# A two-layer gated attention block: the second attention taken batch by batch

### What does this kernel compute?

```python
q = (query @ Wq).reshape(b, sq, NUM_HEADS, HEAD_DIM).transpose(0, 2, 1, 3)
k = (key @ Wk).reshape(b, sk, NUM_KV_HEADS, HEAD_DIM).transpose(0, 2, 1, 3)
v = (value @ Wv).reshape(b, sk, NUM_KV_HEADS, HEAD_DIM).transpose(0, 2, 1, 3)
k = jnp.repeat(k, rep, axis=1)
v = jnp.repeat(v, rep, axis=1)
scores = jnp.einsum('bhqd,bhkd->bhqk', q, k) * scale
probs = jax.nn.softmax(scores, axis=-1)
out = jnp.einsum('bhqk,bhkd->bhqd', probs, v)
out = out.transpose(0, 2, 1, 3).reshape(b, sq, DIM)
return out @ Wo
```

### What does the change do?

- The order of units becomes batch by batch, 8 key heads each. Scores are taken for two heads at a time as one product of 256 columns: 96 rows of the contraction hold the high and low parts of keys and queries for two heads, so that one product does the work of the three passes. Queries go out to DRAM and come back in this layout; keys are read straight from `k1_rows`.
- The value products swap operands: the transposed probabilities are stationary, and 17 columns move, the 16 of the value and one of ones, which gives the sum of the exponentials. The separate sum reduction and the division on GpSimd go; the division is made on the results, 16 heads at a time.
- The copies of transposed probabilities alternate between ScalarE and VectorE.
- Transpose, splitting, output projection, addition and statistics of a batch are done inside the units of the next batch, in PSUM bank `extra`; scores have three banks instead of four. The norm takes batches in two halves of four; the first half is placed inside the units of the later batches.
- The hardware loop is replaced by straight code. The first norm of the earlier feed-forward part uses the same class, with four tiles of space instead of eight.

The diff, without removed lines of the rewritten function (they stand above), semaphore declarations and repeated edits:

```diff
--- before.py
+++ after.py
@@ -107,7 +107,7 @@
-        M.k1_dram = nc.dram_tensor("k1_dram", [2, KV1, 2, DH1, TOK], F32, kind="Internal").ap()
+        M.q_rows = nc.dram_tensor("q_rows", [2, D, TOK], F32, kind="Internal").ap()
...
@@ -618,9 +617,6 @@
-            for part in range(2):
-                for twice in range(2):
-                    sp.dma_start(M.k1_dram[part, :, twice, :, :], M.k1_rows[part]).then_inc(s_ktwice, 16)
...
@@ -1068,151 +1063,168 @@
 def attention1_phase(nc, M, sb, sem, wo1, gq, gs, gz, nibble_shift):
+    UNITS = NB * KV1
+    ROWS = 2 * 3 * DH1
+    VW = DH1 + 1
+    LAG_T, LAG_V = 3, 4
+    rows16 = lambda a, part: slice((3 * a + part) * DH1, (3 * a + part + 1) * DH1)
+        kd = sb("kd", [P, 2, KV1, 2, S], F32R, local)
+        qs = sb("qs", [P, 2, 2 * KV1, S], F32R, local)
+        prob = sb("prob1", [P, 4, HALF], F32, local)
+        probT = sb("probT1", [P, 2, HALF], F32, local)
+        attn = sb("attn1", [P, 2, D], F32, local)
+        aT_hi = sb("aT_hi", [P, KT, S], F32R, local)
+        aT_lo = sb("aT_lo", [P, KT, S], F32R, local)
+        xn = sb("xn1", [P, QUAD, D], F32, local)
+        vones = sb("vones", [P, NB, KV1, VW], F32, local)
+        rec = sb("rec1", [P, 2, QUAD * REP1], F32, local)
+        ln = HalfNorm(M, sem, "f1_ln", xn)
+        by_k = lambda bank: bank[:, :].rearrange("p (k s) -> p k s", k=KT)
+        by_head = lambda bank: bank[:, 0:QUAD * REP1 * VW].rearrange("p (h e) -> p h e", e=VW)
+        extra = M.pj[3]
+        at_step = lambda c: NB * c + 12
+        out_steps = lambda c: (NB * c + 14, NB * c + 15)
+        acc_step = lambda c: NB * c + 16
+        ln_step = lambda t: NB * (t + 4) + 17
+        LN_EARLY = 3
+        STEPS = NB * (NB - 1) + 17
+        ln_bank = lambda t: extra if t < LN_EARLY else M.pj[t % 3]
+        wo_steps = [2 + k for k in range(KT)]
...
         @block.sync
         def _(sp):
+            def load_keys(b):
+                for a in range(2):
+                    for part, src in enumerate((0, 1, 0)):
+                        sp.dma_start(kd[rows16(a, part), b % 2, :, a, :].bitcast(F32),
+                                     M.k1_rows[src].rearrange("j d t -> d j t")[:, :, tile(b)]).then_inc(s_in[b % 2], 16)
+            def load_queries(b):
+                for a in range(2):
+                    for part, src in enumerate((0, 0, 1)):
+                        sp.dma_start(qs[rows16(a, part), b % 2, :, :].bitcast(F32),
+                                     M.q_rows[src].rearrange("(u a d) t -> a d u t", a=2, d=DH1)[a][:, :, tile(b)]).then_inc(s_in[b % 2], 16)
+            def store_queries(j):
+                for t in range(KT):
+                    n = KT * j + t
+                    sp.wait_ge(s_qhi, n + 1)
+                    sp.dma_start(M.q_rows[0][t * P:(t + 1) * P, half(j)], q_hi[:, t, half(j)].bitcast(F32)).then_inc(s_qout[j], 16)
+                    sp.wait_ge(s_qlo, n + 1)
+                    sp.dma_start(M.q_rows[1][t * P:(t + 1) * P, half(j)], q_lo[:, t, half(j)].bitcast(F32)).then_inc(s_qout[j], 16)
+            for b in range(2):
+                sp.wait_ge(s_zero, b + 1)
+                load_keys(b)
+            store_queries(0)
+            sp.wait_ge(s_qout[0], 16 * 2 * KT)
+            load_queries(0)
+            load_queries(1)
             for k in range(KT):
                 sp.wait_ge(s_w_lo, k + 1)
+                sp.wait_ge(s_proj, 2 * KT)
                 sp.dma_start(M.w_raw[:, k, :], wo1[:, k, :]).then_inc(M.s_wraw[k], 16)
+            store_queries(1)
             sp.dma_start(M.shift[:, :], nibble_shift).then_inc(M.s_shift, 16)
+            for b in range(2, NB):
+                if b == 4:
+                    sp.wait_ge(s_qout[1], 16 * 2 * KT)
+                    for u in range(3):
+                        load_gptq(sp, (M.raw_first, M.scale_first, M.zeros_first), M.s_first_in[u], gq, gs, M.zp, 0, u)
+                sp.wait_ge(s_score, NB * (b - 1))
+                load_keys(b)
+                load_queries(b)
         @block.gpsimd
         def _(pool):
+            for i in range(2):
+                pool.memset(kd[:, i, :, :, :].rearrange("p j a k -> p (j a k)").bitcast(F32), 0.0).then_inc(s_zero, 1)
+            pool.memset(vones[:, :, :, :], 1.0).then_inc(s_ones, 1)
+            pool.wait_ge(s_ones, 1)
+            pool.tensor_copy(vones[:, :, :, 0:DH1].rearrange("p b j d -> p (b j) d"),
+                             M.v1[:, :, :, :].rearrange("p b j d -> p (b j) d")).then_inc(s_vin, 1)
         @block.scalar
         def _(act):
             for k in range(KT):
                 act.wait_ge(M.s_wraw[k], 16)
                 act.activation(w_hi[:, k, :], M.w_raw[:, k, :], ACT.Copy).then_inc(s_w_hi, 1)
             for n in range(2 * KT):
+                j, t = divmod(n, KT)
                 act.wait_ge(s_proj, n + 1)
+                act.activation(q_hi[:, t, half(j)], M.pj[n % 4][:, :], ACT.Copy, scale=DH1 ** -0.5).then_inc(s_qhi, 1)
+            for n in range(STEPS + 1):
+                if n in wo_steps:
                     k = wo_steps.index(n)
                     act.wait_ge(M.s_wraw[k], 32)
                     act.activation(w_hi[:, k, :], M.w_raw[:, k, :], ACT.Copy).then_inc(s_w_hi, 1)
+                m = n - LAG_T
+                if 0 <= m < UNITS and m % 2 == 0:
+                    act.wait_ge(s_pT, m + 1)
+                    if m >= 2:
+                        act.wait_ge(s_pv, m - 1)
+                    act.activation(probT[:, 0, :], M.tp[0][:, :], ACT.Copy).then_inc(s_pTc[0], 1)
                 if n < UNITS:
+                    act.wait_ge(s_nmax, n + 1)
+                    if n >= 4:
+                        act.wait_ge(s_pT, n - 3)
                     for a in range(REP1):
+                        last = act.activation(prob[:, n % 4, tile(a)], M.pj[n % 3][:, tile(a)], ACT.Exp,
                                               bias=nmax[:, n % 4, a:a + 1])
                     last.then_inc(s_exp, 1)
+                for c in range(NB):
+                    if n == at_step(c):
+                        act.wait_ge(s_at, c + 1)
+                        if c:
+                            act.wait_ge(s_out, c)
+                        act.activation(aT_hi[:, :, :], by_k(extra), ACT.Copy).then_inc(s_ahi, 1)
+                if n == acc_step(QUAD - 1) + 1:
+                    ln.root(act, 0)
+                for t in range(LN_EARLY):
+                    if n == ln_step(t):
+                        ln.high(act, t, ln_bank(t))
+            ln.high(act, LN_EARLY, ln_bank(LN_EARLY))
+            ln.root(act, 1)
+            for t in range(QUAD, NB):
+                ln.high(act, t, ln_bank(t))
         @block.vector
         def _(dve):
@@ -1220,55 +1232,73 @@
             for k in range(KT):
                 split_w(k, k + 1)
             for n in range(2 * KT):
+                j, t = divmod(n, KT)
                 dve.wait_ge(s_qhi, n + 1)
+                dve.scalar_tensor_tensor(q_lo[:, t, half(j)], M.pj[n % 4][:, :], DH1 ** -0.5,
+                                         q_hi[:, t, half(j)], op0=ALU.mult, op1=ALU.subtract).then_inc(s_qlo, 1)
+            def normalize_half(q):
+                c, i = divmod(q, 2)
+                sums, heads = rec[:, i, :], by_head(M.sc[i])
+                dve.wait_ge(s_pv, QUAD * (q + 1))
+                if i == 0 and c >= 2:
+                    dve.wait_ge(s_at, c - 1)
+                dve.reciprocal(sums, heads[:, :, DH1]).then_inc(s_rec, 1)
+                dve.wait_ge(s_rec, q + 1)
+                dve.tensor_tensor(attn[:, c % 2, i * 256:(i + 1) * 256].rearrange("p (h d) -> p h d", d=DH1),
+                                  heads[:, :, 0:DH1], sums.unsqueeze(2).broadcast_to([P, QUAD * REP1, DH1]),
+                                  ALU.mult).then_inc(s_norm, 1)
+            for n in range(STEPS + 1):
+                if n < UNITS:
+                    dve.wait_ge(s_score, n + 1)
+                    scores = M.pj[n % 3][:, :].rearrange("p (a k) -> p a k", a=REP1)
+                    if n >= 4:
+                        dve.wait_ge(s_exp, n - 3)
+                    dve.tensor_reduce(nmax[:, n % 4, :], scores, AX.X, ALU.max, negate=True).then_inc(s_nmax, 1)
+                m = n - LAG_T
+                if 0 <= m < UNITS and m % 2 == 1:
+                    dve.wait_ge(s_pT, m + 1)
+                    if m >= 2:
+                        dve.wait_ge(s_pv, m - 1)
+                    dve.tensor_copy(probT[:, 1, :], M.tp[1][:, :]).then_inc(s_pTc[1], 1)
+                m = n - LAG_V
+                if m >= QUAD and m % QUAD == 0 and m // QUAD <= 2 * NB:
+                    normalize_half(m // QUAD - 1)
+                if n in wo_steps:
                     split_w(wo_steps.index(n), KT + wo_steps.index(n) + 1)
+                for c in range(NB):
+                    if n == at_step(c):
+                        dve.wait_ge(s_ahi, c + 1)
```

(180 more changed lines are left out.)

120 lines of the change are left out of this document (removed).

### Where does the old version spend its time?

The page is one execution under the profiler, slowest core; times in us unless marked ns, Lnnn a source line. Parts: engine busy times, 40 slices in busy tenths (PEclk is TensorE's granted clock), DMA queues, the critical chain, the costliest instruction groups (busy, mean ns, idle before and its releaser), DMA issues. The chain is left out here.

```text
span 1557.7 us, 24646 instructions
## 1 busy us (share of the span) xinstructions
PE 1454.6 (93%) x7373; PEld 1212.8 (78%) x7374; DVE 1135.4 (73%) x1835; ACT 858.2 (55%) x2000; POOL 429.2 (28%) x408
## 2 busy tenths in 40 slices
PE   4779999999999999999999998999978999789998
PEld 3657887887888888888878887888766788578877
DVE  7587898889788887888987146685554888777733
ACT  5277477476676666674764342564324888233221
POOL 4323332333343143143333110000005555043300
PEclk8999999999999999999999999999999999989999
DMA  5411210310302212112112003110004442054201
GB/s 172 162 52 48 89 50 31 103 45 20 114 34 66 68 54 69 52 47 88 44 37 74 1 28 127 55 41 1 1 1 108 100 104 76 1 166 124 65 14 41
DMA packets 66138, 100.17 MB, mean 64 GB/s; under 512 B 8679, under 2 KB 33928, under 8 KB 65928
## 3 DMA queue, kind: packets, MB, share of 16 engines
q1 hardware_dynamic: 58300, 84.26, 17.3%
q0 software_dynamic: 2240, 7.34, 1.8%
q10 hardware_dynamic: 5548, 7.94, 1.4%
HBM read 84.62 MB, written 12.80 MB: 63 GB/s over the span
## 5 line engine op out<-in xcount | busy, mean ns | idle before, releaser
L199 DVE SCALAR_TENSOR_TENSOR ncode<-nsign,ncode 128x512 f32<-128x512 bf16 (+1 forms) x462 | 366.1, 793 | 61.2 <-ACT nsign L736 28.2
L736 ACT ACTIVATE nsign<-nnorm 128x512 bf16<-128x512 f32 x420 | 247.5, 626 | 51.6 <-DVE ncode L199 46.5
L668 POOL CAST qk_hi<-raw_qk 128x512 fp32r<-128x512 f32 x62 | 44.9, 724 | 369.3 <-PE pj L941 355.5
L744 ACT ACTIVATE prob<-prob,nmax 128x128 f32<-128x128 f32 x256 | 99.2, 389 | 50.2 <-DVE nmax L856 50.2
L939 PE MATMUL pj<-v_hi,cT_hi 128*128 128x512 f32 x264 | 104.3, 395 | 7.0 <-ACT V L701 7.0
L939 PE MATMUL pj<-cT_hi,qk_hi 128*128 128x512 f32 x256 | 105.9, 414 | 0.3 <-ACT V L701 0.2
L940 PE MATMUL pj<-v_lo,cT_hi 128*128 128x512 f32 x264 | 103.4, 392 | 0.0
L939 PE MATMUL pj<-xT_hi,qk_hi 128*128 128x512 f32 x256 | 101.3, 396 | 0.5 <-ACT V L701 0.5
L941 PE MATMUL pj<-cT_hi,qk_lo 128*128 128x512 f32 x256 | 101.8, 398 | 0.0
L940 PE MATMUL pj<-cT_lo,qk_hi 128*128 128x512 f32 x256 | 101.8, 397 | 0.0
L941 PE MATMUL pj<-v_hi,cT_lo 128*128 128x512 f32 x256 | 100.1, 391 | 0.0
(11 more groups left out here) (250 smaller groups left out, 3778.9 us busy)
## 6 DMA issues: line engine op xcount, KB each, us to landing
raw_qk<-in_wqk SPq DMA_DIRECT2D x31, 512.0 KB, 4.4
raw_o<-in_wo SPq DMA_DIRECT2D x32, 256.0 KB, 2.7
nraw<-in_nf_src POOLq DMA_DIRECT2D x28, 256.0 KB, 4.1
raw_v<-in_wv SPq DMA_DIRECT2D x28, 256.0 KB, 4.5
nf_dq<-nraw ACTq DMA_DIRECT2D x28, 256.0 KB, 2.8
raw<-nf_dq SPq DMA_DIRECT2D x22, 256.0 KB, 2.9
raw_first<-in_gq SPq DMA_DIRECT2D x18, 256.0 KB, 2.8
k1d_hi<-k_dram SPq DMA_DIRECT2D x32, 128.0 KB, 2.6
```

Of the source, the lines that this page charges most:

```text
L199: return dve.scalar_tensor_tensor(code, sign, float(NF4_CODE[k + 1]), code, op0=ALU.min, op1=ALU.max)
L668: pool.tensor_copy(dst, src).then_inc(s_whi, 1)
L736: act.activation(nsign[:, k % 4, :], nnorm[:, c % 2, :], ACT.Sign, bias=-nf4_threshold(lev)).then_inc(s_nsign, 1)
L744: e = act.activation(prob[:, h % 2, tile(b)], prob[:, h % 2, tile(b)], ACT.Exp, bias=nmax[:, h % 2, b:b + 1], accum_out=rsum[:, h % 2, b:b ...
```

### How long did it take before?

| | before |
|---|---|
| time, median of 3 (us) | 1556.19 (1554.77 to 1556.57) |
| profiled execution (us) | 1559.65, span 1557.7 |
| TensorE busy | 1454.6 us, 93% |
| VectorE busy | 1135.4 us, 73% |
| ScalarE busy | 858.2 us, 55% |
| GpSimd busy | 429.2 us, 28% |
| granted clock, mean | 0.977 |
| moved by DMA | 100.17 MB |

### Faster or slower?

Run time went up by 2.4%.

The changed kernel takes 1594.14 us (1589.56 to 1599.24, 4 runs) against 1556.38 us before (4 runs): a ratio of 1.0239, 95% interval 1.0207 to 1.027, so 38 us slower, where 12 us faster had been forecast. The profiled execution took 1599.24 us, its span is 1597.5 us.

What follows compares the result with a forecast made beforehand. The prediction took TensorE to bound the second attention, with ScalarE and VectorE close behind. Tail -20, units +9 and start +3 gave -8 us; smoother pipelining's 4 made it -12, so 1544 us, between 1530 and 1560.

Steps and rivals of the forecast that it cites:

- the price of the units: Second attention's loop: a unit would take 1.94 us against 1.80, giving back 9 us over 64 units.
- passes of 0.15 us: Rival in the value products: weight loads not hidden, 0.15 us per pass instead of 0.11; with 6 us query stall, 1564 us.
- The value products' pace: In the units: 17 columns move instead of 128, but weight loads keep the eight passes near 0.85 us.
- The tail: After the last value products: 36.2 us of projection and norm shrink to about 16, a gain of 20.
- The work inside the units: Per unit on TensorE: scores fall from 0.55 to 0.25 us; projection adds 0.34 and transposes 0.06.
- the sum: Whole kernel: -20 for the tail, +9 for the units, +3 for the start, together -8 us.
- smoother pipelining: In the units: no loop turns and no GpSimd in the chain should return some 4 us more.
- The start: Before the first scores: queries through DRAM and output weights queued behind them cost perhaps 3 us more.

### Why was the prediction wrong?

**The main cause.** The changed kernel spends 112 us of the units of its second attention (one unit is four query heads of one batch) with TensorE at 1.2 GHz instead of 2.4. The clock falls in or behind waits of TensorE, and the units do not bring it back, because their value products move only 17 columns for each load of 128 stationary ones. In the changed kernel the clock came back only when an output projection with 512-column products had run. With nothing changed but 119 moving columns in place of 17, it was back among plain units and at 1.2 GHz for 21 us instead of 112; the kernel took 1553.76 us instead of 1594.14, and its units 151.3 us instead of 193.0. The kernel before with its value products cut to 17 columns, and nothing else changed, lost the clock behind a wait of 2.63 us that costs the unedited kernel no clock, stayed at 0.50 through all its units and took 1632.02 us.

**The step that failed: the price of the units.** The prediction reckoned 1.94 us per unit from durations of the kernel before, all of them at full clock, and never asked whether the changed units would keep it. It noted that the value products would move 17 columns instead of 128 and treated this as neutral, since the weight load sets the pace. For the pace that was right: at full clock eight passes take 0.81 us with 17 columns, with 119, and in the kernel before where its value window has 128 columns. For the clock it was the decisive difference. At 1.2 GHz a unit takes 2.98 us instead of 1.58, and 112 us of the units ran so.

The way to a slower kernel that the prediction did name, passes of 0.15 us, was not taken: a pass kept 0.10 us. Nor do its terms give its 1564 us: 0.04 us more for eight passes in 64 units and 3 us more of stall on top of 1544 make 1567.5. The chance of 0.12 for slower stood on that mechanism, and the kernel became slower by another.

**What busy means.** TensorE is recorded as busy for every microsecond of 1204 to 1240, its weight loads for 3.5 to 4.0 of every 4 us, and it runs at 1.2 GHz; after the 512-column products of a projection it has 2.4 GHz again, at the same busy share. The Trainium skill, "TensorE: Matmul & The Clock Gate", in "What's actually happening", says that the gate passes a share of the clock pulses that depends on how busy the engine has lately been. The two levels of that section are the two in this trace, but the busy time of a profile is not the activity that keeps the clock here: 4.00 of 4.00 us with the clock at 0.50.

**The value products' pace.** That weight loads keep eight passes near 0.85 us held: the trace has 0.81 / 8 = 0.10 us per pass at full clock, and 1.56 / 8 = 0.20 us at the lower one. The Trainium skill, "TensorE: Matmul & The Clock Gate", in "LDWEIGHTS (loading the stationary operand)", gives the load's time as the number of columns divided by 1.2, in ns, which for 128 columns is an estimate of 107 ns. The trace agrees at full clock; at the lower clock its passes are nearly twice as far apart as that.

**The tail.** Moving projection and norm of all batches but the last into the units was to leave 16 us of 36.2 and gain 20. From the last value product's start the tail went from 36.5 to 17.8 us, a gain of 18.7. This step held, though part of the last projection runs at 1.2 GHz.

**The work inside the units.** The unit was mis-sized in both kernels, and the two errors nearly cancel, which is luck. In the kernel before, 1.80 us is the price of only half of the units. Those of every second key head, whose value window has 64 columns, take 2.11 us:

```profile
1202.17 0.50 PE L1291 MATMUL pj<-k1d_hi,qr 128*128 128x512 f32 x1
...
1203.26 1.09 PE L1314 MATMUL sc<-probT,vwin 128*64 128x128 f32 x8
1204.28 0.50 PE L1291 MATMUL pj<-k1d_hi,qr 128*128 128x512 f32 x1
```

The mean is 1.96. In the changed kernel, with the clock kept by 119 columns, one batch takes 16.96 us on TensorE (start of one batch's transposes at 1216.78, of the next at 1233.74), or 2.12 per unit, where eight units at 1.94 made 15.5 us. Scores take 0.33 us, not 0.25 (0.6 us per batch), the projection 2.94 and not 2.7, and 0.7 us go in waiting for the division just ahead of the transposes. So a unit costs 0.16 us more than before, and the sum had 0.14.

What the sum put at nothing are the waits of TensorE where the first half of the norm stands inside the units: 2.19, 1.99 and 1.86 us in the changed kernel, and 2.20, 1.98 and 1.99 with 119 columns. Ahead of the first, ScalarE loads activation tables twice, 1.28 us each (at 1304.77 and 1306.29), for the norm's root and back for the exponentials. No run isolates the 4 us that smoother pipelining was to return.

**The start.** The forecast had 3 us for the queries and the output weights. In the profiles TensorE waits 7.5 us in the changed kernel between its query projection and its first value product (2.31, 1.49 and 3.66), and 4.0 in the kernel before (1.41 and 2.63), so 3.4 more: the size was about right. With the weights loaded earlier and the division's wait avoided, 119 columns took 1548.58 us instead of 1553.76, and 17 columns 1584.4 instead of 1594.14. These gains of 5.2 and 9.7 us differ by less than the runs of one kernel scatter.

**What stays open.** Why 17 columns do not bring the clock back. Widening the value products does bring it back. Issuing the score products twice also moves more columns per unit, and there the clock held over 60 us, but every return still followed an output projection, and the kernel took 1601.76 us. So it isn't shown whether the streaming of the value products counts in particular or that of the whole unit. Nor is it shown why some waits take the clock and others of the same length do not: 1.98 us did not with 119 columns, 0.77 us did two times of three with 17.

### What carries over to other kernels?

Before pricing a change by durations from a trace, ask at which granted clock they were taken and whether the new mix of instructions still earns it; an engine can be recorded as busy all the time and run at half clock. Look for two things in the rows: the wait behind which the clock falls, and what runs before it rises. When an operand swap leaves few moving columns for each stationary load, look for columns that hide under the load: here 119 instead of 17 cost nothing and brought back 40 us. And price a unit over a whole turn of its loop: one unit of 1.80 us stood here beside others of 2.11.

### What did the runs show of the hardware that was not expected?

- Columns that nobody needs made the kernel faster: 17, 68 and 119 moving columns take 0.81, 0.82 and 0.81 us per eight passes at full clock, but the mean clock over the units is 0.71, 0.86 and 0.93.
- In the units of these profiles every fall to 1.2 GHz lies in a wait of TensorE or up to 2.5 us behind one, and these waits are 0.77 us to 4.10 us long. With 17 columns every return followed products of 512 columns. With 119 columns the clock was back in 3.5 us after both falls at the norm; in the changed kernel the stretches that begin there last 10.5 and twice 20.5 us.
- TensorE stayed at 1.2 GHz for about 200 us without a recorded gap between its products through the units of the kernel before with 17-column products. It had 2.4 GHz again within 4 us of starting dense 512-column products (projection from 1397.9, full pace from 1401.7).
- The pace of the weight loads slows with the clock: eight passes of the 17-column products take 0.81 us at one level and 1.56 at the other.
